# One block for a shared network and an attention: projections pulled into the last chunks, nine row scatters moved behind

**Trace summary.** One profiled execution on the slowest core, in us unless ns is written; L12 is line 12 of the kernel. 1 busy time (PEld: TensorE's weight loads), 2 busy tenths in 40 slices (PEclk: granted clock), 3 DMA queues, 4 the chain that ended last, 5 costly groups with the idle time before them and its releaser, 6 DMA issues.

```text
span 623.4 us, 13018 instructions
## 1 busy us (share of the span) xinstructions
PE 575.2 (92%) x3642; PEld 399.2 (64%) x3642; DVE 484.2 (78%) x1708; ACT 358.8 (58%) x888; POOL 365.7 (59%) x477
## 2 busy tenths in 40 slices
PE   4998789689999999999999999999999998999993
PEld 4766576456566566666655666656565554899992
DVE  6498556578899998988898988988986777677772
ACT  4863243126777777767676777676776665332320
POOL 3303767456676676666675756766764323377775
PEclk9999899768999999999999999999999999999997
DMA  9535556677877777877777767777787863133332
GB/s 288 215 135 177 173 166 206 156 170 172 191 181 178 171 181 191 189 175 171 189 171 171 178 148 174 185 167 183 150 194 167 224 193 107 44 34 31 35 32 25
DMA packets 51370, 98.01 MB, mean 157 GB/s; under 512 B 7154, under 2 KB 26482, under 8 KB 51174
## 3 DMA queue, kind: packets, MB, share of 16 engines
q1 hardware_dynamic: 33344, 71.92, 48.9%
q10 hardware_dynamic: 11462, 20.64, 10.1%
q0 software_dynamic: 6496, 4.62, 5.7%
HBM read 26.40 MB, written 19.87 MB: 74 GB/s over the span
## 4 chain that ended last, share of the span: by engine, by line
PE 51%; DMA 9%; POOL 9%; issue 5%; ACT 2%; DVE 2%; SPq 2%; ACTq 0%; POOLq 0%; DVEq 0%
PE bank L1437 14%; PE bank L1422 13%; PE bank L1329 12%; POOL out L1145 7%; DMA KQ<-dkq 6%; PE bank L1347 4%; PE bank L1445 3%; PE bank L1486 2%; DMA out<-ye,token 1%; DMA KQ<-mxT 1%; PE bank L1493 1%; SPq L1055 1%; PE bank L1465 1%; ACT prob L1289 1%; ACT dkq L1159 1%
## 5 line engine op out<-in xcount | busy, mean ns | idle before, releaser
L1622 DVE CUSTOM_DVE_ANT_0 scratch<-bank,late 128x512 bf16<-128x512 f32 (+3 forms) x512 | 234.1, 486 | 32.6 <-PE bank L1422 25.7
L1289 ACT ACTIVATE prob<-bank 128x512 f32<-128x512 f32 (+3 forms) x512 | 205.0, 438 | 75.1 <-PE bank L1437 73.8
L1437 PE MATMUL bank<-KQ 98*128 98x256 f32 (+2 forms) x512 | 183.0, 375 | 5.9 <-ACT prob L1289 4.1
L1134 POOL TENSOR_SCALAR_AFFINE_SELECT prob<-prob 128x256 f32<-128x256 f32 x256 | 106.3, 418 | 116.0 <-ACT prob L1289 115.6
L1422 PE MATMUL bank<-KQ 96*128 96x256 f32 (+2 forms) x512 | 165.4, 373 | 2.3 <-DVE mx L1622 1.5
L1437 PEld LDWEIGHTS bank<-KQ 98*128 98x128 f32 x512 | 96.4, 190 | 71.4 <-ACT prob L1289 54.5
L1422 PEld LDWEIGHTS bank<-KQ 96*128 96x128 f32 x512 | 97.8, 194 | 55.7 <-issue 28.0
L1329 PE MATMUL bank<-prob,v_all 128*9 128x256 f32 (+3 forms) x1024 | 92.4, 435 | 0.9 <-POOL prob L1134 0.9
L1145 POOL DMA_INDIRECT out<-ye,token x38 | 59.3, 1561 | 33.1 <-issue 17.4
L1347 PE MATMUL bank<-stk,wl 96*128 96x512 f32 x120 | 52.2, 443 | 3.5 <-PEq L286 2.3
L359 POOL DMA_INDIRECT sorted_x<-xn,pos x32 | 32.0, 1001 | 39.1 <-DVEq L824 30.2
(11 more groups left out here) (171 smaller groups left out, 929.8 us busy)
## 6 DMA issues: line engine op xcount, KB each, us to landing
KQ<-dkq SPq DMA_DIRECT2D x192, 256.0 KB, 3.9
stk<-latent ACTq DMA_DIRECT2D x39, 256.0 KB, 4.7
latent<-qkH SPq DMA_DIRECT2D x8, 512.0 KB
latent<-qkL SPq DMA_DIRECT2D x8, 512.0 KB
sorted_x<-pad_sb SPq DMA_DIRECT2D x10, 260.0 KB, 3.7
stk<-latent SPq DMA_DIRECT2D x9, 256.0 KB, 4.5
x<-in_x SPq DMA_DIRECT2D x8, 256.0 KB, 5.8
out<-x SPq DMA_DIRECT2D x8, 256.0 KB, 2.3
```

What stands on the lines that cost most here:

```text
L1134: nc.gpsimd.affine_select(out=diag, in_=diag, compare_op=ALU.is_ge, fill=0.0, base=0, pattern=[[0, 2], [1, P]], channel_multiplier=-1).the ...
L1289: nc.scalar.activation(prob[:, n % 4, cell, at:at + PW[j]], ST[i % 2][:, lo - q0:T - q0], ACT.Exp, scale=SCALE).then_inc(exp_done, 1)
L1437: nc.tensor.matmul(ST[b][:, 0:T - q0], KQ[0:SROWS, 0, n % SLOTS, T * b + P * j:T * b + P * (j + 1)], KQ[0:SROWS, 1, n % SLOTS, T * b + q0: ...
L1622: nc.vector.tensor_tensor_reduce(scratch[:, i % 2, 0:w], S[k % SBANKS][:, 0:w], mask[:, T - w:T], 1.0, MASKED, ALU.add, ALU.max, mx[:, m % ...
```

**Starting point.**

| what | value |
|---|---|
| times of three executions | 632.13, 630.61, 628.52 us (median 630.61) |
| span of the profiled execution | 623.4 us |
| own time of the profiled execution | not among the three; the median is 7.2 us above the span |
| PE busy | 575.2 us, 92% of the span |
| DVE, POOL, ACT busy | 484.2, 365.7, 358.8 us |

**Task.**

```python
xn = _layernorm(x)
# attention: q, k, v -> latents of 32 per head; rotation by position; causal softmax
q_lat = q_lat * cos + _rotate_half(q_lat) * sin
k_lat = k_lat * cos + _rotate_half(k_lat) * sin
q_for_k = q_lat @ wqk_w.T + wqk_b
att = softmax(where(causal, (q_for_k @ k_lat.T) * L ** -0.5, -inf))
y = (att @ v_lat) @ l2o_w.T + l2o_b ...  @ cproj_w.T + cproj_b
# feed-forward: shared SwiGLU for every token, and the one expert that the router picks
shared_out = _swiglu(x, sw1, sw2, sw3)
switched[token] = p * _swiglu(x, ew1[e], ew2[e], ew3[e])   # e = top-1 of 7
out = x + attention + 0.5 / total_weight * shared_out + switched / total_weight
```

**Modification.**

- Both programs stand in one Block; each engine runs from its part of the first into its part of the second, with no barrier. The waits at the end of the first are gone or stand where the data are used: `row_sorted` and `base_out` on ACT at step 2, the stored latents and `stk_set` at the projections.
- The eight pieces of group 0 stand at nine consecutive places from chunk 3's first on: (3,0), (3,1), (3,2), (4,0) ... (5,1). The two query products move from chunks 6 and 7 to 5 and 6.
- Group 1's eight projections and rotations, which stood at the start of the attention, stand in chunks 6 and 7 (`next_group`), in banks 7, 4 and 5.
- The last output of the shared network goes to bank 7, and waits for two rotations of group 1 instead of the addition of chunk 6.
- SP copies the rows of ones and fills KQ for the first four heads as soon as group 0 is done, ahead of the last stores.
- Scatters: runs of 6, 5, 3, 2, 2, 2, 3 (23), and the nine left in steps -3, -2, -1, three each.
- `latent_scores(1, 0)` moves from before the first step into step -2. KQ has its slots ahead of its two halves, and some tiles are placed in another order.

```diff
@@ one Block; each engine runs first.<engine>, then second.<engine> @@
+            with nc.Block() as block:
+                @block.tensor
+                def _(pe):
+                    first.tensor(pe)
+                    second.tensor(pe)
...
+SCATTERS = (6, 5, 3, 2, 2, 2, 3)
+SCATTER_STEPS = 3
+FIRST_LATENT_AT = 4
...
-        PROJECT = {(c, place): 2 * (c - 3) + place - 1 for c in range(3, 7) for place in (1, 2)}
+        PROJECT = {divmod(9 + n, 3): n for n in range(len(PIECES))}
+        NEXT = {(6, 1): (0,), (6, 2): (1,), (7, 0): (2, 3), (7, 1): (4, 5), (7, 2): (6, 7)}
-        XT, VBK, HB, QB, SY, FB = bank[0:2], bank[2:4], bank[0:4], bank[4:6], bank[6], bank[7]
+        XT, VBK, HB, QB, FB = bank[0:2], bank[2:4], bank[0:4], bank[4:6], bank[7]
+        SY, G1B = [bank[6]] * (CHUNKS - 1) + [bank[7]], [FB] * 2 + QB * 3
...
@@ SP, end of the shared network @@
-                store_base(CHUNKS - 1)
-                sp.wait_ge(latent_out, 32 * CHUNKS)
-                sp.wait_ge(late_in, 16)
-                for G in range(3):
-                    sp.wait_ge(stk_set[G], 48)
...
@@ SP, start of attention @@
-            for i in range(OUT_SEMS):
-                sp.wait_ge(base_out[i], 16 * CHUNKS // OUT_SEMS)
+        sp.wait_ge(given.xc_low, CHUNKS)
+        sp.wait_ge(given.minus_set, 1)
+        for half in range(PT // T):
+            sp.dma_start(KQ[KROWS:SROWS, 0:SLOTS - 1, 0, T * half:T * (half + 1)].bitcast(F32),
+                         minus.unsqueeze(1).to_broadcast([SROWS - KROWS, SLOTS - 1, T])).then_inc(ones_set, 16)
+        sp.wait_ge(given.k0_low, 2)
+        sp.wait_ge(given.q0_low, 2)
             fill(0)
+        fill(1)
+        given.store_latents(CHUNKS - 1)
+        given.store_base(CHUNKS - 3)
+        fill(2)
+        fill(3)
+        given.store_base(CHUNKS - 2)
+        given.store_base(CHUNKS - 1)
...
@@ POOL @@
-                scatter(11)
+            scatter(SCATTERS[0])
...
-                pool.wait_ge(row_sorted, 16 * NT)
-                pool.wait_ge(k0_low, 2)
-                pool.wait_ge(q0_low, 2)
...
+        given.scatter(SCATTERS[6])
             add_k(1, 0)
             add_k(1, 1)
...
             for n in range(FIRST, LAST):
+            if n < FIRST + SCATTER_STEPS:
+                given.scatter((NT - sum(SCATTERS)) // SCATTER_STEPS)
...
@@ PE @@
                     pe.wait_ge(sh_gate, 3 * c + 3)
-                    if c:
+                if c == CHUNKS - 1:
+                    pe.wait_ge(g1_used, 2)
+                elif c:
                         pe.wait_ge(so_added, c)
...
+            def next_group(c, place):
+
+                for n in NEXT.get((c, place), ()):
+                    if n == 0:
+                        pe.wait_ge(stk_set[1], 48)
+                        pe.wait_ge(q0_full, 2)
+                    elif n == 2:
+                        pe.wait_ge(qk_low, 2 * CHUNKS)
+                    elif n != 3:
+                        pe.wait_ge(g1_used, max(1, n - 1))
+                    kd = 2 - 2 * (n // 4) + n % 2
+                    half = n // 2 % 2
+                    nc.tensor.matmul(G1B[n][:], wl2[:, kd, :], stk[:, 1, 1 - n // 4, T * half:T * (half + 1)],
+                                     start=True, stop=True).then_inc(g1_ready, 1)
...
-            for part in range(4):
-                for ab in range(2):
-                    project(1, part, ab)
-            latent_scores(1, 0)
             for n in range(FIRST, LAST):
...
+                if n == FIRST + 1 and at == FIRST_LATENT_AT:
+                    pe.wait_ge(given.so_added, CHUNKS)
+                    latent_scores(1, 0)
...
@@ DVE @@
+            def next_group(c, place):
+
+                for n in NEXT.get((c, place), ()):
...
+                    dve.wait_ge(g1_ready, n + 1)
+                    if n == 5:
+                        dve.wait_ge(ones_set, 32)
+                    nc.vector.scalar_tensor_tensor(turns[2 * k + ab][:, half], G1B[n][:], lat_b[:, kd:kd + 1],
+                                                   (cosr, sinr)[ab], ALU.add, ALU.mult).then_inc(g1_used, 1)
...
-            nc.vector.memset(ysb[0:SROWS - KROWS, :], -1.0).then_inc(minus_set, 1)
+        dve.wait_ge(g1_used, 8)
             nc.vector.memset(Y[:], 0.0).then_inc(y_clear, 1)
...
-            for part in range(4):
-                for ab in range(2):
-                    rope(1, part, ab)
```

More of the change, by code:

```diff
@@ L5 @@
 from contextlib import ExitStack
+from dataclasses import dataclass
 F32 = mybir.dt.float32
@@ L172, in build @@
             base_out = [sem(f"base_out{i}") for i in range(OUT_SEMS)]
-            prologue(nc, d, bank, sem, early, tile_expert, const_row, wout, wl2, v_all, late, stk, dkq, latent, sorted_x, out,
-                     base_out)
-            attention(nc, d, bank, sem, sb, early, late, wout, wl2, v_all, stk, turns, dkq, (w13, w13H, w13L, w2),
-                      latent, tile_expert, const_row, sorted_x, out, under, base_out)
+            ones_set, g1_ready, g1_used = sem("ones_set"), sem("g1_ready"), sem("g1_used")
@@ new lines, in build @@
+            minus = turns[3][0:SROWS - KROWS, 0:T]
+            first, given = prologue(nc, d, bank, sem, early, tile_expert, const_row, wout, wl2, v_all, late, stk, dkq,
+                                    latent, sorted_x, out, base_out, minus, turns, ones_set,
+                                    g1_ready, g1_used)
+            second = attention(nc, d, bank, sem, sb, early, late, wout, wl2, v_all, stk, turns, dkq,
+                               (w13, w13H, w13L, w2), latent, tile_expert, const_row, sorted_x, out, under, base_out,
+                               minus, given, ones_set, g1_used)
@@ new lines, in build, with _ @@
+            with nc.Block() as block:
[3 more added lines that the diff above has]
+                    second.tensor(pe)
+                @block.sync
+                def _(sp):
+                    first.sync(sp)
+                    second.sync(sp)
+                @block.gpsimd
+                def _(pool):
+                    first.gpsimd(pool)
+                    second.gpsimd(pool)
+                @block.scalar
+                def _(act):
+                    first.scalar(act)
+                    second.scalar(act)
+                @block.vector
+                def _(dve):
+                    first.vector(dve)
+                    second.vector(dve)
@@ L179, in prologue @@
+@dataclass(frozen=True)
+class Programs:
+    sync: object
+    gpsimd: object
+    scalar: object
+    tensor: object
+    vector: object
+@dataclass(frozen=True)
+class Given:
+    xc_low: object
+    latent_out: object
+    stk_set: object
+    k0_low: object
+    q0_full: object
+    q0_low: object
+    sh_gate: object
+    so_added: object
+    qk_low: object
+    row_sorted: object
+    minus_set: object
+    scatter: object
+    store_latents: object
+    store_base: object
 def prologue(nc, d, bank, sem, early, tile_expert, const_row, wout, wl2, v_all, late, stk, dkq, latent, sorted_x, out,
-             base_out):
+             base_out, minus, turns, ones_set, g1_ready, g1_used):
@@ new lines, in prologue, with scatter, store_base @@
+        tiles = iter(range(NT))
+        def scatter(count):
+            for _ in range(count):
+                t = next(tiles)
+                nc.gpsimd.indirect_dma_start(sorted_x, bass.IndirectOffsetOnAxis(pos[:, t:t + 1], 0), xn[:, t, :],
+                                             None).then_inc(row_sorted, 16)
+        def store_base(c):
+            nc.sync.wait_ge(so_added, c + 1)
+            nc.sync.dma_start(out[TC * c:TC * (c + 1), :].rearrange("(t p) c -> p t c", p=P),
+                              x[:, c, :, :]).then_inc(base_out[c % OUT_SEMS], 16)
@@ L973, in attention @@
     MXT = M[0:2 * QT, 0:P]
-    def projected(G, part, ab):
-        return PA if G > 1 else (PA, ST[0], ST[1])[(2 * part + ab) % 3]
-    y_clear, minus_set, ones_set = sem("y_clear"), sem("minus_set"), sem("ones_set")
+    y_clear = sem("y_clear")
     stk_in = [sem(f"stk_in{i}") for i in range(2)]
```

2159 lines of the change are left out of this document (1086 added, 1073 removed).

**Forecast.** PE, busy 92% of the span, was taken as the bound. Terms −10.2 + 6.8 − 0.3 + 1.4 + 0 gave −2.3, with holds gone −8.8; on the 630.61 us median, 621.8 us (0.45), range 617.5 to 632.

**Outcome.** Faster: a run takes 0.59% less time than it did.

Over twenty executions of each the kernel before takes 627.71 us (median), the changed one 624.55 us. The ratio is 0.9941, 95% interval 0.9917 to 0.9965: faster by 0.6%, some 3.7 us, where 8.8 us were forecast. (The ratio is one of means, 624.65 over 628.29 us, without two slow executions of the kernel before, 636.17 and 636.27 us.) The sign and the range held, the size did not: less than half of the gain arrived.

The account below looks back on a forecast made before the run.

Parts of the forecast that it names:

- Holds: Chunks 4 and 5: PE's signals reach DVE and ACT late near long scatter runs; shorter runs remove this, −6.5 us.
- Clock: PE's new stop in chunk 3 lowers the granted clock, +1.4 us; stops in chunks 4 and 5 add nothing.
- The rival that had it at 624.6 us: Clock falls at every stop: chunks 4 and 5 pay 1.4 us each too, holds gone; −6.0 us, chance 0.10.
- Projections in three places: Chunks 3 to 5: PE waits for DVE's rotation before group 0's second projection; +2.0, +2.4, +2.4 us, together +6.8.
- Chunks 6 and 7: Chunk 7: waits of 1.18 and 1.72 us go, six projections (1.4) and a 1.2 us wait come; −0.3 us.
- Junction: Last shared output to first score: barrier and eight projections leave the path, 15.7 us becomes 5.5; −10.2 us.
- First steps: First attention steps: faster clock buys little, nine scatters on POOL might cost; 0, between −1.5 and +3.8 us.
- the case in which the holds stay: Rival: late signals in chunks 4 and 5 remain despite shorter scatter runs; 628.3 us, chance 0.27.
- more runs, more holds: Rival: short scatter runs also delay PE's signals, two more holds of 6.5 / 2 us each; 634.8 us, chance 0.12.
- The cover of the fills: Junction: first four fills, 3.8 us a head, start some 10 us ahead of the first score; losing this costs 3.8.

Follow-up runs that it names:

- E2: The kernel before with its 32 scatters in runs of 6, 6, 6, 5, 5, 4 at the same points; 622.42 us, ratio 0.9915 to the kernel before.
- E1: The changed kernel with its first scatters in long runs again (11, 7, 3, 1, 0, 0, 1); 629.26 us, ratio 1.0036 to the kernel before.
- E6: The changed kernel with first scatters in runs of 2, 2, 2, 1, 2, 2, 12, the last in chunk 7; 633.27 us in a single run.
- E4: The changed kernel with eight useless matmuls on PE at its waits in chunks 3, 4, 5 and 7; 622.18 us, ratio 0.9893 to the kernel before.
- E5: The changed kernel with its nine late scatters in steps -2 (five) and -1 (four); 622.46 us, ratio 0.9914 to the kernel before.
- E3: The changed kernel with DVE's rotation at place 0 ahead of the chunk's low halves; 613.89 us, ratio 0.9782 to the kernel before.
- E8: E3 with four useless matmuls on PE in each of steps -2 and -1; 615.99 us, ratio 0.9812 to the kernel before.
- E7: E3 with the nine late scatters in steps -2 and -1, as in E5; 614.51 us, ratio 0.9802 to the kernel before.

**Why the prediction was right, and where it was wrong.**

Right were the sign, the mechanism of the two long holds and the order of size of most terms. The sum of −8.8 us became −2.44 us at step 4 in the traces. By its steps, read from one execution of each kernel:

- **Holds**, −6.5 forecast. E2 shows −7.3 us in chunks 4 and 5, and 5.94 us at the first score. E1 and E6 show that a run of 11 or 12 brings a hold back, and that it stands where the run stands; the run of 7, which held a signal before, held none in E1. The reading of five runs and two delays was enough for the long runs. That short ones hold nothing was too strong: two signals came 1.35 and 1.38 us late behind runs of three.
- **Clock**, +1.4 forecast: this is the step that failed. It took the stops of 2.4 us as too short to lower the clock, being nearer to 1.72 than to 3.79 us, and the one of chunk 3 as long enough. It was the other way round: chunk 3's stop, 2.15 us, left the clock at 1.00, and stops of 2.15, 2.65 and 2.45 us in chunks 4, 5 and 7 each ended in a fall to the 1.2 GHz level. By E4 that is 1.57 + 1.54 + 0.73 = 3.8 us, 2.4 more than the sum had. The price of one fall was right (1.4 forecast); which stops would pay it was not. The length of a stop alone does not decide it between 2.15 and 2.54 us: two stops of 2.15 us came out differently, and in E5 the clock fell behind chunk 3's stop of 2.17 us and not behind chunk 4's of 2.54. The warning of the Trainium skill ("TensorE: Matmul & The Clock Gate", section "HAM oscillation — how this bites in real kernels"), that repeated gaps bring the clock down again and again, comes nearer to these rows, with three falls behind four stops, than the interpolation did. The rival that had it at 624.6 us had only two extra falls, with a chance of 0.10.
- **Projections in three places**, +2.0 + 2.4 + 2.4. Chunk 3 gave +0.7 (out 2 moved from 64.42 to 65.11): the rotation came out at 60.3, not 61.6, since DVE did not wait 1.16 us for ACT there as before. Chunks 4 and 5, against E2's 8.69 and 9.04 and without the clock, +2.7 and +2.6. Together 0.8 too much in the forecast.
- **Chunks 6 and 7**, −0.3 forecast. Out 4 to out 7 takes 26.24 us, 23.60 before: +2.6, of which 0.7 is the third fall of the clock. The other 1.9 us stands against −0.3. The wait for the latents, 2.45 us and not 1.2, makes 1.2 of the difference, and it came with the late signal: without that, in E1, E3 and E5 to E8, it is 1.14 to 1.31 us, as forecast. In E3, without the late signal and the fall, the stretch takes 24.42 us, still 1.1 more than forecast; PE is busy 2.0 us longer there than before (22.62 against 20.61 us), where 1.4 was put down.
- **Junction**, −10.2 forecast, −8.55 measured. The chain was right; E5 without the late signal takes 5.57 us where 5.5 was forecast. What was missing is the signal that came 1.38 us late behind a run of three. In E1, E3, E4 and E8, with the same run in the same place, it is 0.34 to 0.37 us late.
- **First steps**, 0 between −1.5 and +3.8 forecast, +1.7 measured (36.72 against 35.03). Of this, 0.87 us is the wait for a fill at 155.11. E1, E2, E3, E5, E7 and E8 have such waits too, of 0.51 to 0.94 us each, and take 36.1 to 37.7 us; before and E4 have none, E6 one of 0.16, and they take 34.7 to 35.8. E2 has no scatter in these steps, so the nine scatters are not shown to be the cause. Why the fills come late there, and the other 0.8 us, stay open.

With the differences of these lines (−0.8 holds, +2.4 clock, −0.8 projections, +2.2 chunks 6 and 7, +1.65 junction, +1.7 first steps) the −8.8 becomes −2.4.

The range held because it reached over the case in which the holds stay. They did not stay; a different loss of about the same size took their place, so that the time fell inside is in part luck. So is its nearness to the 624.6 us of the rival in which the clock falls: the base of 630.61 us was 2.9 us above the median of twenty, and on that base the ratio makes 626.9 us.

Of the other rivals, "more runs, more holds" was right in kind and wrong in price. By the point that was to decide, a signal over 1 us late near a run of 2 to 6, it came true twice, but with 2.7 us for both instead of 6.5, and in the other executions no addition is over 0.8 us late near a short run. The cover of the fills was as long as thought: no score waits for one up to step 0; the wait at 155.11 comes later.

**What to carry to other kernels.**

When work is pulled forward into a pipeline, look at what stands ahead of it on the engine that answers: here two low halves ahead of a rotation, which nobody needed first, cost PE a stop and, behind most of these stops, half its clock for some 3.5 us, and moving one line on DVE more than tripled the gain. Price a new stop of PE as itself plus a possible fall of the clock (1.9 and 1.5 us here), not as itself alone; one trace does not tell which stops will pay for the fall. And where receivers wait with no visible releaser, or start late behind a named one, look at what the other engines do over that whole stretch: splitting POOL's runs of scatters alone, in the kernel before, was worth 0.85%.
